# Partial sums laid out as pairs of units, and the fifth bank of ScalarE written into them

**Trace summary.** One profiled execution on the slowest core, in us unless ns is written; L12 is line 12 of the kernel. 1 busy time (PEld: TensorE's weight loads), 2 busy tenths in 40 slices (PEclk: granted clock), 3 DMA queues, 4 the chain that ended last, 5 costly groups with the idle time before them and its releaser, 6 DMA issues.

```text
span 253.3 us, 3738 instructions; the slowest of 8 cores (248.7 to 253.3 us)
## 1 busy us (share of the span) xinstructions
PE 239.4 (94%) x1064; PEld 185.7 (73%) x1064; DVE 215.9 (85%) x455; ACT 180.6 (71%) x619; POOL 213.7 (84%) x138
## 2 busy tenths in 40 slices
PE   7746989999899999999999999999999999999895
PEld 3736665867688678868886788678867886788794
DVE  7425694999999999997999799979997999799962
ACT  3603275984699669976997699769975997699512
POOL 6786293897479979999999999999999999999930
PEclk9995999999999999999999999999999999999999
DMA  6995029957000188009900800090000000000000
GB/s 134 284 319 212 1 88 282 263 179 237 0 1 0 35 218 311 21 3 237 309 35 2 247 3 0 0 247 3 4 0 0 0 5 0 0 0 1 3 0 0
DMA packets 9062, 23.33 MB, mean 92 GB/s; under 512 B 1473, under 2 KB 1730, under 8 KB 8658
## 3 DMA queue, kind: packets, MB, share of 16 engines
q1 hardware_dynamic: 8624, 22.89, 30.5%
q0 software_dynamic: 416, 0.21, 0.5%
q10 hardware_dynamic: 2, 0.00, 0.0%
HBM read 22.29 MB, written 0.80 MB: 91 GB/s over the span
## 4 chain that ended last, share of the span: by engine, by line
PE 76%; DVE 15%; issue 6%; ACT 2%; POOL 0%; POOLq 0%; DVEq 0%; ACTq 0%
PE ps_a L1070 29%; PE ps_d L1070 22%; PE ps L1012 8%; DVE parts L744 5%; DVE y L756 4%; PE ps L1159 3%; PE ps_a L1105 2%; PE ps_d L1105 2%; PE ps_a L1076 1%; PE ps L1037 1%; DVE parts L734 1%; PE ps L1076 1%; DVE xs L762 1%; ACT pools L589 1%; DVE z L800 1%
## 5 line engine op out<-in xcount | busy, mean ns | idle before, releaser
L580 ACT ACTIVATE pools<-ps_a,rows 128x128 f32<-128x128 f32 x564 | 154.5, 398 | 18.9 <-PE ps_a L1070 17.6
L744 DVE SCALAR_TENSOR_TENSOR parts<-ps_d,rows,parts 128x128 f32<-128x128 f32 x304 | 82.6, 342 | 11.8 <-PE ps_d L1070 9.6
L473 POOL TENSOR_TENSOR paired_sum<-pools 128x1024 f32<-128x1024 f32 x31 | 74.8, 2412 | 12.5 <-ACT pools L580 12.0
L756 DVE TENSOR_REDUCE y<-parts 128x128 f32<-128x1024 f32 x31 | 62.0, 1999 | 0.0
L1070 PE MATMUL ps_a<-wh,yh 128*128 128x512 f32 x141 | 54.9, 390 | 0.0
L1070 PE MATMUL ps_a<-wl,yh 128*128 128x512 f32 x141 | 52.5, 391 | 1.2 <-DVE yl L817 0.8
L1070 PE MATMUL ps_a<-wh,yl 128*128 128x512 f32 x141 | 52.5, 391 | 0.0
L1070 PE MATMUL ps_d<-wh,yl 128*128 128x512 f32 x107 | 42.0, 392 | 0.0
L1070 PE MATMUL ps_d<-wl,yh 128*128 128x512 f32 x107 | 41.8, 390 | 0.0
L1070 PE MATMUL ps_d<-wh,yh 128*128 128x512 f32 x107 | 41.7, 390 | 0.0
L1070 PEld LDWEIGHTS ps_a<-wl,yh 128*128 128x128 f32 x141 | 26.5, 188 | 7.4 <-DVE yl L817 1.3
(11 more groups left out here) (123 smaller groups left out, 241.3 us busy)
## 6 DMA issues: line engine op xcount, KB each, us to landing
xs<-x_dram SPq DMA_DIRECT2D x35, 256.0 KB, 5.0
w_plain<-in_filter SPq DMA_DIRECT2D x1, 2048.0 KB, 13.3
looked<-x_last SPq DMA_DIRECT2D x1, 2048.0 KB, 14.4
xp<-x_dram SPq DMA_DIRECT2D x7, 256.0 KB, 3.3
parts<-in_filter SPq DMA_DIRECT2D x1, 1024.0 KB
parts<-in_filter SPq DMA_DIRECT2D x2, 512.0 KB
w<-in_w_top SPq DMA_DIRECT2D x2, 512.0 KB, 6.3
looked<-in_small_tables SPq DMA_DIRECT2D x1, 960.0 KB
```

Of the source, the lines that this page charges most:

```text
L473: nc.gpsimd.tensor_tensor(paired_sum[:, :, :], pools[:, e % 2, 0:n, :], pools[:, e % 2, n:2 * n, :], ALU.add).then_inc(paired, 1)
L580: ins = nc.scalar.activation(pools[:, e % 2, HB * a + i, :], ps_a[number % A_RING][:, i * N:(i + 1) * N], ACT.Copy, scale=rows[:, x:x + 1])
L744: ins = nc.vector.scalar_tensor_tensor(out=parts[:, e, i, :], in0=bank[:, i * N:(i + 1) * N], scalar=rows[:, x:x + 1], in1=parts[:, e, i, ...
L756: nc.vector.tensor_reduce(y1[:, e, :], parts[:, e, 0:PART_UNITS, :].rearrange("p u n -> p n u"), AX.X, ALU.add).then_inc(reduced, 1)
```

**Starting point.**

| | before |
|---|---|
| time, median of 3 (lowest, highest) | 256.28 us (255.63, 256.7) |
| the profiled execution: its time; span of its slowest core | 255.22 us; 253.3 us |
| PE (TensorE) busy | 239.4 us, 94% |
| DVE (VectorE) busy | 215.9 us, 85% |
| POOL (GpSimd) busy | 213.7 us, 84% |
| ACT (ScalarE) busy | 180.6 us, 71% |
| chain that ended last: PE; DVE; issue; ACT | 76%; 15%; 6%; 2% |
| `tensor_reduce` of `parts` on DVE (L756) | 31 times, mean 1999 ns |
| merge on POOL (L497) | 17 times, mean 1345 ns |
| pair on POOL (L473) | 31 times, mean 2412 ns |
| DVE multiply and add of a unit (L744) | 304 times, mean 342 ns |
| ACT scaled copy of a unit (L580) | 564 times, mean 398 ns |

**Computes.**

```python
def _cin_forward(inputs, filters):       # filters: (1, 1024, 128), (1, 4096, 128)
    x0 = prev = inputs
    outs = []
    for W in filters:
        z = jnp.einsum('bhd,bmd->bhmd', x0, prev)
        b, h, m, d = z.shape
        z = z.reshape(b, h * m, d)
        cur = jax.nn.relu(jnp.einsum('bpd,pn->bnd', z, W[0]))
        prev = cur
        outs.append(cur)
    return jnp.sum(jnp.concatenate(outs, axis=1), axis=-1)

z = _cin_forward(e, (filter_0, filter_1))
h = jnp.maximum(jnp.concatenate([z, dense_ctx], axis=1) @ W_top1 + b_top1, 0.0)
h = jnp.maximum(h @ W_top2 + b_top2, 0.0)
y = h @ W_top3
```

**Modification.**

`parts` becomes [dim, pair, column, 2], so that two units stand side by side, column by column: the two values of a pair are 8 contiguous bytes, and a unit alone is read or written with a step of 8 bytes. It grows from 8 to 12 units per dim. ScalarE writes the four units of a fifth bank into units 8 to 11 of `parts`; `folded_sum`, its semaphore and `merge` go, and `fold` always writes units 4 to 7 of `parts`. ScalarE's first bank of a dim waits for the pairs of two dims before instead of the merged sum. The reduction of a dim sums 12 units where there were five banks, else 8, over both inner axes.

```diff
@@ -92,17 +92,13 @@
     return sum(len(banks_of(engine, *divmod(g, DC))) for g in range(DC * q + e))
 
 
-def folds_before(g):
-
-    return sum(len(banks_of("A", *divmod(i, DC))) > POOLED for i in range(g))
-
-
 POOLED = 4
 PAIR_UNITS, FOLD_UNITS = POOLED * HB // 2, POOLED * HB // 4
 
 
 FOLD_AT = HB
-PART_UNITS = FOLD_AT + FOLD_UNITS
+FIFTH_AT = FOLD_AT + FOLD_UNITS
+PART_UNITS = FIFTH_AT + HB
 
 
 Z_AT = (0, 1, 2)
@@ -170,12 +166,11 @@
         lane_values = sb("lane_values", [P, 2])
         less_high = sb("less_high", [P, 2])
         less_w = sb("less_w", [P, N])
-        folded_sum = sb("folded_sum", [P, HB, N])
         wh1 = sb("wh1", [P, F * N], F32R)
         wl1 = sb("wl1", [P, F * N], F32R)
         yh = [sb(f"yh{p}", [P, COLS], F32R) for p in range(2)]
         yl = [sb(f"yl{p}", [P, COLS], F32R) for p in range(2)]
-        parts = sb("parts", [P, DC, PART_UNITS, N])
+        parts = sb("parts", [P, DC, PART_UNITS // 2, N, 2])
         pools = sb("pools", [P, 2, (POOLED + 1) * HB, N])
         paired_sum = sb("paired_sum", [P, 2 * HB, N])
         y1 = sb("y1", [P, DC, N])
@@ -214,7 +209,7 @@
 
         zb = xs[0][:, :, :].rearrange("b j c -> b (j c)").rearrange("b (e j p) -> b e j p", e=DC, j=U0)
 
-        w1_raw = parts[:, :, :, :].rearrange("p e u n -> p (e u n)")
+        w1_raw = parts[:, :, :, :, :].rearrange("p e k n t -> p (e k n t)")
         W1_PART = F * N // 4
 
         far_z = looked[:, 0:F * P].rearrange("p (h b) -> p h b", b=P)
@@ -290,7 +285,6 @@
         dve_taken = sem("dve_taken")
         added = sem("added")
         paired = sem("paired")
-        folded = sem("folded")
         merged = sem("merged")
         reduced = sem("reduced")
         acc0_made = sem("acc0_made")
@@ -331,6 +325,18 @@
 
         MLP_LOADS = 5
 
+        def units_of_part(e, first, end):
+
+            return parts[:, e, first // 2:end // 2, :, :].rearrange("p k n t -> p k t n")
+
+        def unit_of_part(e, u):
+
+            return parts[:, e, u // 2, :, u % 2]
+
+        def part_units(q, e):
+
+            return PART_UNITS if len(banks_of("A", q, e)) > POOLED else FIFTH_AT
+
         def rows_of_slice(j):
 
             return slice(0, SHIFTS * HALF if j == U0 - 1 else P)
@@ -457,18 +463,11 @@
                 pool.wait_ge(z_far_made, v - 1)
                 nc.gpsimd.tensor_tensor(z[:, U0 - 1, :], xs[p][:, U0 - 1, :], xp[p][:, 0, :], ALU.mult).then_inc(z_made, 1)
 
-            def is_five(q, e):
-
-                return len(banks_of("A", q, e)) > POOLED
-
             def pair(q, e):
 
                 g, n = DC * q + e, PAIR_UNITS
                 if g:
-                    if is_five(*divmod(g - 1, DC)):
-                        pool.wait_ge(folded, folds_before(g))
-                    else:
-                        pool.wait_ge(merged, g)
+                    pool.wait_ge(merged, g)
                 pool.wait_ge(act_taken, banks_before("A", q, e) + POOLED)
                 nc.gpsimd.tensor_tensor(paired_sum[:, :, :], pools[:, e % 2, 0:n, :], pools[:, e % 2, n:2 * n, :],
                                         ALU.add).then_inc(paired, 1)
@@ -477,25 +476,10 @@
 
                 g, n = DC * q + e, FOLD_UNITS
                 pool.wait_ge(paired, g + 1)
-                if is_five(q, e):
-                    if g:
-                        pool.wait_ge(merged, g)
-                    to, made = folded_sum[:, :, :], folded
-                else:
-                    if g >= DC:
-                        pool.wait_ge(reduced, g - DC + 1)
-                    to, made = parts[:, e, FOLD_AT:PART_UNITS, :], merged
-                nc.gpsimd.tensor_tensor(to, paired_sum[:, 0:n, :], paired_sum[:, n:, :], ALU.add).then_inc(made, 1)
-
-            def merge(q, e):
-
-                g = DC * q + e
-                pool.wait_ge(folded, folds_before(g) + 1)
-                pool.wait_ge(act_taken, banks_before("A", q, e) + POOLED + 1)
                 if g >= DC:
                     pool.wait_ge(reduced, g - DC + 1)
-                nc.gpsimd.tensor_tensor(parts[:, e, FOLD_AT:PART_UNITS, :], folded_sum[:, :, :],
-                                        pools[:, e % 2, POOLED * HB:, :], ALU.add).then_inc(merged, 1)
+                first, second = (paired_sum[:, i:i + n, :].rearrange("p (k t) n -> p k t n", t=2) for i in (0, n))
+                nc.gpsimd.tensor_tensor(units_of_part(e, FOLD_AT, FIFTH_AT), first, second, ALU.add).then_inc(merged, 1)
 
             def far_product():
 
@@ -559,8 +543,6 @@
                         far_product()
                     pair(q, e)
                     fold(q, e)
-                    if is_five(q, e):
-                        merge(q, e)
 
             pool.wait_ge(acc0_made, QS)
             sum_over(acc0[:, :], sum0, 1, sum0_made)
@@ -571,13 +553,16 @@
 
                 g, own = DC * q + e, banks_of("A", q, e)
                 if a == 0 and g >= 2:
-                    act.wait_ge(merged, g - 1)
+                    act.wait_ge(paired, g - 1)
+                if a == POOLED and g >= DC:
+                    act.wait_ge(reduced, g - DC + 1)
                 number = banks_before("A", q, e) + a
                 act.wait_ge(act_filled, number + 1)
                 for i in range(HB):
                     h = HB * own[a] + i
                     x = h * D + DC * q + e
-                    ins = nc.scalar.activation(pools[:, e % 2, HB * a + i, :], ps_a[number % A_RING][:, i * N:(i + 1) * N], ACT.Copy,
+                    to = unit_of_part(e, FIFTH_AT + i) if a == POOLED else pools[:, e % 2, HB * a + i, :]
+                    ins = nc.scalar.activation(to, ps_a[number % A_RING][:, i * N:(i + 1) * N], ACT.Copy,
                                                scale=rows[:, x:x + 1])
                 ins.then_inc(act_taken, 1)
 
@@ -731,8 +716,9 @@
                 bank, h, d = ps_d[number % D_RING], HB * banks_of("D", q, e)[a], DC * q + e
                 if a == 0:
                     x = rows[:, 0:F * D].rearrange("p (f d) -> p f d", d=D)[:, h:h + HB, d:d + 1]
-                    nc.vector.tensor_tensor(parts[:, e, 0:HB, :], bank[:, :].rearrange("p (h n) -> p h n", n=N),
-                                            x.broadcast_to((P, HB, N)), ALU.mult).then_inc(dve_taken, 1)
+                    nc.vector.tensor_tensor(units_of_part(e, 0, HB), bank[:, :].rearrange("p (k t n) -> p k t n", t=2, n=N),
+                                            x.rearrange("p (k t) d -> p k t d", t=2).broadcast_to((P, HB // 2, 2, N)),
+                                            ALU.mult).then_inc(dve_taken, 1)
                     return
                 before = (HB - 1) * (number - g - 1)
                 for i in range(HB):
@@ -741,8 +727,8 @@
                         dve.wait_ge(added, before - HB + 1 + i + 1)
                     else:
                         dve.wait_ge(dve_taken, number)
-                    ins = nc.vector.scalar_tensor_tensor(out=parts[:, e, i, :], in0=bank[:, i * N:(i + 1) * N],
-                                                         scalar=rows[:, x:x + 1], in1=parts[:, e, i, :],
+                    ins = nc.vector.scalar_tensor_tensor(out=unit_of_part(e, i), in0=bank[:, i * N:(i + 1) * N],
+                                                         scalar=rows[:, x:x + 1], in1=unit_of_part(e, i),
                                                          op0=ALU.mult, op1=ALU.add)
                     ins.then_inc(added if i < HB - 1 else dve_taken, 1)
 
@@ -753,8 +739,11 @@
                     dve.wait_ge(y1_rectified, q)
                 dve.wait_ge(dve_taken, banks_before("D", q, e + 1))
                 dve.wait_ge(merged, g + 1)
-                nc.vector.tensor_reduce(y1[:, e, :], parts[:, e, 0:PART_UNITS, :].rearrange("p u n -> p n u"),
-                                        AX.X, ALU.add).then_inc(reduced, 1)
+                n = part_units(q, e)
+                if n > FIFTH_AT:
+                    dve.wait_ge(act_taken, banks_before("A", q, e + 1))
+                nc.vector.tensor_reduce(y1[:, e, :], parts[:, e, 0:n // 2, :, :].rearrange("p k n t -> p n k t"),
+                                        AX.XY, ALU.add).then_inc(reduced, 1)
 
             def full_product(e, first=0, last=U0 - 2):
```

**After the run.** The kernel now needs 0.92% less time.

The kernel now takes 253.95 us, median of 5 runs (253.38 to 254.34), against 256.34 us for the kernel before in the same comparison. The ratio is 0.9908, 95% interval 0.9893 to 0.9924: faster by 0.9%.

What follows compares the result with a forecast made beforehand. TensorE was taken to set the pace in the middle, VectorE in two stretches, at the start and in the last quarter; 0.9 + 1.3 = 2.2 us off 256.28 gave 254.1 us, range 252.8 to 255.8 us.

Steps and rivals of the forecast that it cites:

- Nothing in the middle: From 145 to 175 us TensorE is busy 30.00 of 30.00 us, so shorter reductions and removed merges gain nothing.
- The price of a reduction: VectorE reads pairs at contiguous pace: 1.23 us for 8 units (0.8 less), 1.77 us for 12 (0.25 less).
- The first quarter: Ahead of the low part opening the second quarter, VectorE saves 1.05 us, of which TensorE can use about 0.9.
- The last quarter: Three shorter reductions ahead of the third far product release TensorE's long piece earlier: 0.8 + 0.25 + 0.25 = 1.3 us.
- The sum: First and last quarter together: 0.9 + 1.3 = 2.2 us, from 256.28 to 254.1 us.
- The way to the other side: VectorE's 304 unit additions double their stream at 8-byte steps, 0.13 us each: about 264 us; held unlikely, slower 0.09.
- The merge: In the middle, removing 17 merges of about 1.35 us on GpSimd frees an engine nobody waits for: no gain.

Runs made afterwards that it cites:

- the second comparison: Whole change timed again, beside the pair layout with the merge kept, on the same chip against the kernel before: 254.0 us, ratio 0.9922; pair layout 253.42 us, ratio 0.9912.

**Why the prediction was right.**

The main cause of the gain is the shorter reduction that the pair layout allows. With two units side by side the sum of 8 units takes 1.20 us instead of 2.0 and the sum of 12 takes 1.74; the layout alone, with GpSimd's merge kept, took 253.42 us where the whole change took 254.0 and the kernel before 256.08. With only the order of reading changed, so that the same elements of the whole change are never taken two neighbours in turn, the kernel took 268.17 us, against 255.72 for the kernel before in that comparison.

Four names in what follows: the low part (`yl`) is what VectorE must write before TensorE can begin a quarter, the long piece is the run of 64 matmuls on `looked` near the end, the third far product (VectorE, `looked<-ps,looked`) is what it needs, and a segment is the time between two such events on one core.

- **Nothing in the middle.** The prediction said that TensorE sets the pace there, so that freed time on GpSimd and VectorE is worth nothing. Right: from the second quarter's low part to the last quarter's it took 152.13 us before and 152.14 us after.
- **The price of a reduction.** Forecast 1.23 and 1.77 us, worked out from contiguous multiplications of 512 and 1,024 elements; measured 1.20 and 1.74. The Trainium skill, page "Advanced Engine Details and Errata", section "SBUF Cachelines", says that a line of SBUF has 16 bytes and that at least two hits on a line are needed to hide the latency. The traces agree: two neighbours of 4 bytes per visit cost 1.045 ns per further element, one per visit 1.81 ns ((2932 - 2006) / 512).
- **The first quarter.** Forecast 0.9 us of a possible 1.05; measured 1.03. What VectorE saved ahead of the low part that opens the second quarter (reductions of 1.96 and 2.02 us became 1.74 and 1.21) came through one for one, and with a first reduction of 8 units instead of 12 another 0.53 us came through.
- **The last quarter: the term that was mis-sized.** Forecast 1.3 us, the sum of three shorter reductions ahead of the far product that released TensorE. VectorE did save 1.39 us there, but TensorE's long piece began only 0.66 us earlier. The step took VectorE's saving as TensorE's, without asking when TensorE's own banks would be done. The trace of the kernel before has the answer: from the last quarter's low part to the long piece TensorE was busy for 17.97 of 18.64 us, so that only 0.67 us of waiting could go. After the change it took 17.98 us. With 8 units summed everywhere VectorE was 1.07 us earlier still, and TensorE not at all (17.98 us again). Another 0.24 us lie behind the start of the long piece, 0.23 of them in the piece itself: counted along the chain it took 7.15 us on every core where TensorE had not waited ahead of it, and 7.38 on every core where it had and the clock held; most of that is the first matmul, which overlaps the last one of the banks where there is no wait. In all 0.90 us instead of 1.3.
- **The sum.** 0.9 + 1.3 = 2.2 us were forecast. The segments of the profile give 1.03 + 0.66 + 0.24 = 1.93, and the timed runs 2.4 us and, in the second comparison, 2.1 us; the rest lies in what these segments leave out, mainly the start-up, which differs by up to 5 us from core to core; no run shows why. The total came close in part by luck: the first quarter gave a little more than forecast and the last one less.
- **The way to the other side.** An 8-byte step was to double VectorE's unit additions, for about 264 us. (By the prediction's own terms that is about 268: 304 x 0.13 = 40 us more, less 15 saved on the reductions and 0.4 x 31 = 12 of slack.) It did not: they took 341 ns against 342. ScalarE's copies into the pairs took 386 ns on average (408 into `pools`), GpSimd's folds 1334 ns, against 1353 into `parts` and 1311 into `folded_sum` before.
- **The merge.** 17 merges of 1.35 us vanished from GpSimd, and that was worth nothing. On top of the pair layout it cost the first quarter 0.53 us by the traces, for a sum of 12 units there instead of 8. Alone, without the pair layout, it cost 12.4 us (268.13 against 255.72). Each merge gone there moved four more units to VectorE at 0.93 us apiece; longer waits of VectorE for GpSimd and, on the slowest core, a lower TensorE clock came on top.

**What to carry to other kernels.**

Where an engine sums over an axis that lies far apart in memory, put two elements of 4 bytes that are read in turn side by side, even if every writer then has to step 8 bytes: here the writers paid nothing and the reader went from 1.81 to 1.045 ns per element. When a saving on one engine is to release another, add up the other's own work to the same point; it can gain no more than the time for which it stood idle, here 0.67 us of 1.39. And a stage with slack on an engine absorbs work only up to that slack, other instructions that grow with it included: past it, each quarter in the middle took 26.75 us for 25.46, which makes up 8 of 12 us where 3 to 5 had been expected in all.

**What the runs showed of the hardware.**

**VectorE waits for GpSimd when both of its tensor inputs are in SBUF.** The low part of the far products (`z_far`, one VectorE instruction per quarter) has no fixed length: 1.63 us on average before, 0.99 after, 2.39 with the pairs walked apart (the reduction reads all first members of the pairs, then all second ones). VectorE and GpSimd with the pairs walked apart, timelines of the same stretch:

```profile
141.04 2.47 DVE L794 SCALAR_TENSOR_TENSOR z_far<-z_far,less_high,z 128x512 fp32r<-128x512 f32 x1
```

```profile
140.59 2.37 POOL L472 TENSOR_TENSOR paired_sum<-pools 128x1024 f32<-128x1024 f32 x1
```

and the same two engines in the whole change, where the instruction met the end of a fold:

```profile
210.10 0.87 DVE L794 SCALAR_TENSOR_TENSOR z_far<-z_far,less_high,z 128x512 fp32r<-128x512 f32 x1
```

```profile
209.11 1.30 POOL L482 TENSOR_TENSOR parts<-paired_sum 128x512 f32<-128x512 f32 x1
```

It ends 0.55 us after GpSimd's pair in the one (143.51 and 142.96) and 0.56 us after GpSimd's fold in the other (210.97 and 210.41); in the kernel before it ended at 212.09, 0.55 us after a fold that ended at 211.54. So it is with all 42 instances, seven in each of six kernels: a GpSimd instruction that had begun earlier was under way, and VectorE's ended 0.54 to 0.57 us after it. The Trainium skill, page "SBUF — State Buffer", section "Who interferes with whom", says that a VectorE instruction with two SBUF inputs contends with a GpSimd instruction that reads SBUF, and that the one issued later waits for the whole of the other. These 42 agree. The unit additions, with one input in PSUM, show nothing of the kind (341 to 344 ns in every kernel). So a later VectorE can fall from the end of a short fold into the whole of a pair. From the second quarter on the instruction fell into a pair every time in the two kernels that took 268 us, the one with the pairs walked apart and the one with the merge gone but the units apart (2.47 to 2.53 us each) and met the end of a fold every time in the whole change (0.86 to 0.88). That is how the mean became 2.39 us; it is read from the traces, and no run changes this timing alone.

**TensorE's clock fell on some cores, not on all, behind a wait of 2.6 us.** With the pairs walked apart TensorE stood idle for 2.63 us ahead of its last long piece, and that piece took 8.88 us. The stretches of that kernel on its slowest core, columns as in the earlier trace rows:

```profile
249.00:252.00 3.00, 3.00 (x14) 3.00 (x15) 3.00 (x9) 0.00 (x0) 2.84 (x4) 0.50 0.02 5
252.00:255.00 3.00, 3.00 (x29) 3.00 (x28) 3.00 (x2) 0.31 (x1) 0.36 (x1) 0.99 0.00 0
```

For 3 us the granted clock was 0.50, that is 1.2 GHz, and 14 matmuls ran where 29 ran in the next 3 us at 0.99. Another core of the same execution, core 1, had waited 2.65 us, and its long piece, which began at 248.25 us, ran at full clock in 7.38 us:

```profile
249.00:252.00 3.00, 3.00 (x29) 3.00 (x28) 3.00 (x6) 0.00 (x0) 2.53 (x4) 1.00 0.02 5
```

Of the 16 cores of the two kernels of 268 us all waited 2.61 to 2.67 us there; the piece took 8.81 to 9.01 us on nine of them and 7.38 us on the other seven. What decides between the two no run here shows. In the kernel before, with a wait of 0.67 us, and in the whole change, with none, no core's clock fell there. So a late VectorE cost the slow kernels twice on their slowest cores: the wait, and 1.5 to 1.6 us of slower matmuls behind it.
